# A balanced assignment of tokens to experts: which engine adds up the comparisons of the threshold search

**Trace summary.** One profiled execution on the slowest core, in us unless ns is written; L12 is line 12 of the kernel. 1 busy time (PEld: TensorE's weight loads), 2 busy tenths in 40 slices (PEclk: granted clock), 3 DMA queues, 4 the chain that ended last, 5 costly groups with the idle time before them and its releaser, 6 DMA issues.

```text
span 870.2 us, 15042 instructions
## 1 busy us (share of the span) xinstructions
PE 776.0 (89%) x4837; PEld 663.3 (76%) x4837; DVE 721.0 (83%) x1634; ACT 602.8 (69%) x1240; POOL 345.7 (40%) x460
## 2 busy tenths in 40 slices
PE   6999999999999999521499999999999999899996
PEld 5878888888888887410288888878888888798996
DVE  5589999999999999968889898998989989548441
ACT  2589898899889998410475856757667576685772
POOL 5234666665555547420404304334043240432421
PEclk9999999999999999865599999999999999999999
DMA  7311222222222211010403304123041140411210
GB/s 192 118 41 33 57 58 60 63 59 64 65 60 57 58 41 51 24 49 1 152 1 97 100 1 159 43 79 116 9 159 44 24 159 20 159 43 31 63 37 25
DMA packets 33807, 58.11 MB, mean 67 GB/s; under 512 B 5614, under 2 KB 25538, under 8 KB 33730
## 3 DMA queue, kind: packets, MB, share of 16 engines
q0 software_dynamic: 9216, 28.06, 12.0%
q1 hardware_dynamic: 23554, 28.47, 10.0%
q10 hardware_dynamic: 960, 0.63, 0.2%
HBM read 40.23 MB, written 16.91 MB: 66 GB/s over the span
## 4 chain that ended last, share of the span: by engine, by line
PE 27%; DVE 16%; issue 6%; DMA 5%; POOL 2%; ACT 2%; POOLq 0%; DVEq 0%; ACTq 0%
PE bank L1583 13%; PE bank L1600 12%; DMA hrow<-h_rows,lists 5%; DVE onehot L1200 4%; DVE hlo L1248 2%; POOL hrow L492 1%; DVE above L1104 1%; PE bank L1416 1%; DVE xhat L1256 1%; DVE cnt L1108 1%; DVE nlo L1244 1%; DVE lohot L1185 1%; DVE tokhot L1190 1%; ACT nbT L716 1%; PE bank L1598 1%
## 5 line engine op out<-in xcount | busy, mean ns | idle before, releaser
L492 POOL DMA_INDIRECT hrow<-h_rows,lists x64 | 71.2, 1112 | 241.9 <-DVE lists L1211 222.3
L1600 PE MATMUL bank<-w2hi,hhi 128*128 128x256 f32 x512 | 148.5, 290 | 0.0
L1600 PE MATMUL bank<-w2lo,hhi 128*128 128x256 f32 x512 | 144.6, 282 | 0.0
L1600 PE MATMUL bank<-w2hi,hlo 128*128 128x256 f32 x512 | 144.5, 282 | 0.0
L735 ACT ACTIVATE hf<-bank,b1s 128x512 f32<-128x512 f32 x128 | 87.3, 682 | 79.6 <-DVE hlo L1248 38.4
L1248 DVE TENSOR_TENSOR hlo<-hf,hhi 128x512 fp32r<-128x512 f32 x128 | 87.6, 688 | 53.6 <-ACT hhi L742 52.8
L499 POOL DMA_INDIRECT out_rows<-xhat,lists x64 | 66.7, 1042 | 108.5 <-DVE xhat L1256 93.0
L1410 PE MATMUL bank<-proj,eT 128*128 128x265 f32 (+1 forms) x384 | 99.3, 395 | 1.5 <-DVE r L972 1.5
L1600 PEld LDWEIGHTS bank<-w2hi,hhi 128*128 128x128 f32 x512 | 97.6, 191 | 1.7
L1600 PEld LDWEIGHTS bank<-w2lo,hhi 128*128 128x128 f32 x512 | 97.8, 191 | 1.2
L1600 PEld LDWEIGHTS bank<-w2hi,hlo 128*128 128x128 f32 x512 | 97.5, 190 | 0.0
(11 more groups left out here) (209 smaller groups left out, 1914.3 us busy)
## 6 DMA issues: line engine op xcount, KB each, us to landing
h_rows<-hrow SPq DMA_DIRECT2D x16, 520.0 KB, 3.4
w1s<-in_w SPq DMA_DIRECT2D x8, 1024.0 KB, 5.0
w2s<-in_w SPq DMA_DIRECT2D x8, 1024.0 KB, 8.9
erow<-in_table,row_of POOLq DMA_INDIRECT x64, 3.7
b2s<-in_b SPq DMA_DIRECT2D x8, 128.0 KB, 3.3
hrow<-h_rows,lists POOLq DMA_INDIRECT x64, 3.1
out_rows<-xhat,lists POOLq DMA_INDIRECT x64, 2.7
work<-in_proj ACTq DMA_DIRECT2D x1, 340.0 KB, 3.9
```

Of the source, the lines that this page charges most:

```text
L492: pl.indirect_dma_start(grow[:, kb, s, :], None, h1_rows, which).then_inc(g_rows[kb][s], 16)
L1600: x = mm(banks[2 + s][:, 0:D], h[:, f, a], w[:, f, :], start=False, stop=(f == FC - 1 and n == 2))
```

**Old kernel.**

| what | before |
|---|---|
| median of 3 runs | 870.32 us (869.97 to 872.02) |
| time of the profiled execution | 871.94 us |
| its span | 870.2 us |
| TensorE busy, products | 776.0 us (89%) |
| VectorE busy | 721.0 us (83%) |
| ScalarE busy | 602.8 us (69%) |
| GpSimd busy | 345.7 us (40%) |
| chain of waits | TensorE 27%, VectorE 16%, issue 6%, DMA 5% |

**Reference program.**

```python
def balanced_assignment(scores):
    T, E = scores.shape
    C = T // E
    taken = jnp.zeros((T,), dtype=bool)
    parts = []
    for e in range(E):
        s = jnp.where(taken, -jnp.inf, scores[:, e])
        _, idx = jax.lax.top_k(s, C)
        parts.append(idx)
        taken = taken.at[idx].set(True)
    return jnp.concatenate(parts)

routed = feat[sort_by_expert].reshape(E, C, D)
h = layer_norm(routed, ln_g, ln_b)
h = jax.nn.gelu(jnp.einsum('ecd,edf->ecf', h, w1) + b1[:, None, :])
h = jnp.einsum('ecf,efd->ecd', h, w2) + b2[:, None, :]
out = routed + h
```

**Modification.** A round's comparisons go to TensorE directly. Two products with the matrix of ones, over tiles 0 to 31 and tiles 32 to 63, add into the same 3 or 7 x 32 columns of one PSUM bank. VectorE then sums 32 columns for each candidate out of PSUM, behind the products and not ahead of them, and takes the digit from that float32 sum. The other contents of the bank (ranks, list) move to other columns of it.

```diff
@@ -141,7 +141,7 @@
         masked = sb("masked", [P, NT])
         cand = sb("cand", [P, 7], U32)
         above = sb("above", [P, 7, NT], BF16)
-        cnt = sb("cnt", [P, 7], BF16)
+        cnt = sb("cnt", [P, 7])
         flag = sb("flag", [P, 7])
         digit = sb("digit", [P, 1])
         inc = sb("inc", [P, 3], U32)
@@ -270,6 +270,9 @@
                 stage(e, *which)
 
         LISTS = 4
+        HALF = NT // 2
+        RANKS = 16
+        COUNTS = 512 - 7 * HALF
         JS = NT // LISTS
 
         def wait_after(eng, s, v):
@@ -1103,17 +1106,18 @@
                 c = first[:, :] if v == 0 else cand[:, :].bitcast(F32)
                 ve.tensor_tensor(above[:, 0:n, :], masked[:, :].unsqueeze(1).broadcast_to([P, n, NT]),
                                  c.unsqueeze(2).broadcast_to([P, n, NT]), ALU.is_ge).then_inc(S.above_ready, 1)
-                ve.wait_ge(S.above_ready, STEPS * q + v + 1)
-                with nc.allow_low_precision(reason="counts up to NT are exact in bfloat16"):
-                    ve.tensor_reduce(cnt[:, 0:n], above[:, 0:n, :], AX.X, ALU.add).then_inc(S.cnt_ready, 1)
 
             def take_digit(q, v):
 
                 if q == E - 1:
                     return
+                n = 3 if v == 0 else 7
                 ve.wait_ge(S.cnt_psum, STEPS * q + v + 1)
+                ve.tensor_reduce(cnt[:, 0:n], banks[7][:, COUNTS:COUNTS + n * HALF].rearrange("p (n t) -> p n t", t=HALF),
+                                 AX.X, ALU.add).then_inc(S.cnt_summed, 1)
+                ve.wait_ge(S.cnt_summed, STEPS * q + v + 1)
                 if v == 0:
-                    ve.tensor_scalar(inc[:, :].bitcast(I32), banks[7][:, 0:3], C - 0.5, -1.0, ALU.is_ge, ALU.mult
+                    ve.tensor_scalar(inc[:, :].bitcast(I32), cnt[:, 0:3], C - 0.5, -1.0, ALU.is_ge, ALU.mult
                                      ).then_inc(S.thr_first, 1)
                     ve.wait_ge(S.thr_first, 3 * q + 1)
                     ve.tensor_tensor(inc[:, :], inc[:, :], flips[:, :], ALU.bitwise_and).then_inc(S.thr_first, 1)
@@ -1124,7 +1128,7 @@
                     ve.wait_ge(S.thr_first, 3 * q + 3)
                     ve.tensor_tensor(thr[:, :], thr[:, :], inc[:, 2:3], ALU.bitwise_xor).then_inc(S.thr_ready, 1)
                 else:
-                    ve.tensor_scalar(flag[:, :], banks[7][:, 0:7], C - 0.5, None, ALU.is_ge, ALU.add,
+                    ve.tensor_scalar(flag[:, :], cnt[:, :], C - 0.5, None, ALU.is_ge, ALU.add,
                                      accum_out=digit[:, 0:1]).then_inc(S.flag_ready, 1)
                     ve.wait_ge(S.flag_ready, (STEPS - 1) * q + v)
                     ve.tensor_scalar(inc[:, 0:1], digit[:, :], float(1 << (30 - 3 * v)), None, ALU.mult
@@ -1528,17 +1532,20 @@
                 n = 3 if v == 0 else 7
                 if q == E - 1:
                     return
-                pe.wait_ge(S.cnt_ready, STEPS * q + v + 1)
+                pe.wait_ge(S.above_ready, STEPS * q + v + 1)
                 if v == 0:
                     wait_after(pe, S.listf_ready, q)
-                mm(banks[7][:, 0:n], ones16[:, :], cnt[:, 0:n], start=True, stop=True).then_inc(S.cnt_psum, 1)
+                for h in range(2):
+                    x = mm(banks[7][:, COUNTS:COUNTS + n * HALF], ones16[:, :], above[:, 0:n, h * HALF:(h + 1) * HALF],
+                           start=(h == 0), stop=(h == 1))
+                x.then_inc(S.cnt_psum, 1)
 
             def rank_round(q):
                 wait_after(pe, S.listf_ready, q)
                 pe.wait_ge(S.gteq_ready, 2 * q + 2)
                 g = gteq[:, :, :].rearrange("p g n -> p (g n)")
-                mm(banks[7][:, 128:128 + 2 * NT], later16[:, :], g, start=True, stop=True)
-                mm(banks[7][:, 128 + 2 * NT:128 + 4 * NT], ones16[:, :], g, start=True, stop=True
+                mm(banks[7][:, RANKS:RANKS + 2 * NT], later16[:, :], g, start=True, stop=True)
+                mm(banks[7][:, RANKS + 2 * NT:RANKS + 4 * NT], ones16[:, :], g, start=True, stop=True
                    ).then_inc(S.rank_psum, 1)
 
             def list_piece(q, i):
```

More of the change, by code:

```diff
@@ L222, in tower @@
             score_step scores_saved pool_go dve_go pe_go
-            cand_ready above_ready cnt_ready cnt_psum flag_ready inc_ready thr_ready thr_first
+            cand_ready above_ready cnt_summed cnt_psum flag_ready inc_ready thr_ready thr_first
             masked_ready gteq_ready rank_psum place_steps place_of_ready taken_ready onehot_ready list_psum listf_ready list_ready
@@ L686, in take_list @@
                 wait_after(ac, S.list_ready, q)
-                ac.activation(listf[:, :], banks[7][:, 64:64 + 2 * CT_], ACT.Copy).then_inc(S.listf_ready, 1)
+                ac.activation(listf[:, :], banks[7][:, 0:2 * CT_], ACT.Copy).then_inc(S.listf_ready, 1)
             def round_b2(e):
@@ L1154, in place_tokens @@
                 ve.wait_ge(S.place_of_ready, 1)
-                rk = banks[7][:, 128:128 + 4 * NT].rearrange("p (a g n) -> p a g n", a=2, g=2)
+                rk = banks[7][:, RANKS:RANKS + 4 * NT].rearrange("p (a g n) -> p a g n", a=2, g=2)
                 for g in range(2):
@@ L1549, in list_piece @@
                 for j in range(i * JS, (i + 1) * JS):
-                    x = mm(banks[7][:, 64:64 + 2 * CT_], onehot[:, j // GROUP, :, j % GROUP], tokhot[:, j, :],
+                    x = mm(banks[7][:, 0:2 * CT_], onehot[:, j // GROUP, :, j % GROUP], tokhot[:, j, :],
                            start=(j == 0), stop=(j == NT - 1))
```

**Estimate beforehand.** TensorE, almost without gaps beside the experts, was taken to set the pace. The first search adds 1.4 us and six later searches 4 us (two thirds of roughly 1 us each): about +5 us, 875.3 us, range 867.5 to 880.5.

**Outcome.** The edit hardly moved the run time (+0.46%).

The changed kernel takes 874.72 us (median of 5 runs, 873.99 to 876.44) against 870.74 us (median of 5, 869.97 to 872.02). The ratio is 1.0046 with a 95% interval of 1.0030 to 1.0062: it is slower by 4.0 us. The profiled executions have spans of 873.0 and 870.2 us.

The account below looks back on a forecast made before the run.

Parts of the forecast that it names:

- The round of the first search gets 0.14 us longer, 1.4 us in ten.: First search, before the experts: TensorE needs 0.37 us more, VectorE saves 0.23 us a round; ten rounds add 1.4 us.
- Six counts cost TensorE 0.13 us each, 0.8 us a search.: Later searches, six rounds where TensorE has no gaps: a count costs about 0.25 us instead of 0.12, 0.8 us more.
- The sum behind the last count costs 0.4 us.: End of each later search: the new sum, 0.4 us, stands between count and digit on VectorE's path to the list.
- The first round returns 0.15 us a search.: Later searches: the first round's short sum, which went ahead of the list, returns about 0.15 us.
- The discount of a third: Six later searches: of the roughly 1 us lost in each, two thirds were taken, 4 us.
- The other way, VectorE as the limit, giving 2 us a search back and a time of about 864 us.: With experts, VectorE is the limit; 11 sums 0.23 us shorter return 2 us a search, about 864 us (faster: 0.22).

**Why the prediction was right.**

The forecast was 875.3 us and the measured time is 874.72 us; about 5 us more were forecast and 4.0 us measured. The main cause is the one it named: in each of the six later searches, which run beside an expert's products, the longer counts and the sum behind the last of them bring the finished threshold 1.35 us later after the expert's start (26.2 instead of 24.9 us), 8.1 us over the run. But two of the terms that make up the sum were off, on opposite sides, and their errors nearly cancelled: the main cause was foreseen, and that the number came so close is in part luck.

**The round of the first search gets 0.14 us longer, 1.4 us in ten.** Right: 2.55 us instead of 2.42, 1.26 us in all. The products at the lower clock level took 0.55 us instead of 0.19, the sum of 224 elements 0.39 us where 448 had taken 0.62. With the new form in the first search alone the kernel took 873.35 us, 1.8 us (1.0 to 2.6) more than before.

**Six counts cost TensorE 0.13 us each, 0.8 us a search.** About right: the last count was pushed back by 0.74 us. Beside its neighbours one count cost 0.22 us (forecast 0.25) where the old one cost 0.13 (forecast 0.12), 0.09 us more, and the steps between counts came to 0.09 to 0.13 us, with one step of 0.22 where TensorE waited for a low part that VectorE made behind the later digit. That wait was not in the forecast.

**The sum behind the last count costs 0.4 us.** Too small: it was 0.60, since the two products also take 0.19 us longer to come through. With the new form in the last round alone the threshold came 0.62 us later and the kernel took 875.75 us, 0.47% more. With rounds 5 to 10 together, the late ones, it took 879.46 us, 1.07% more.

**The first round returns 0.15 us a search.** This is the step that failed in size. The short sum of 192 elements leaves VectorE's path from the threshold to the list of tokens whole, 0.38 us, because its replacement is made behind the list. And GpSimd's gathers behind the list then meet VectorE's other work differently, which makes their issues shorter. Neither the second effect nor its size was in the forecast. With the new form in the first round of the later searches alone the kernel took 863.91 us, 0.77% less than before; in four experts' stages the list came 0.38 us earlier after the threshold and the next expert's start 0.94 us earlier after the list. In the changed kernel the new second round takes part of that back, and the lists and the gathers return 5.35 us in all, about 0.9 us for each of the six searches, against the 9.35 us lost ahead of the thresholds (1.26 of them in the first search). Another 0.88 us came back behind the last list, where no search runs, with TensorE's granted clock at the upper level (1.00 over 4 us) where it had fallen to the lower one (0.57 over 4 us).

**The discount of a third** (of roughly 1 us a search "I take two thirds") stood for nothing that the rows showed. It came out near, by luck, because the loss was 1.35 us and the return about 0.9 us a search, each larger than its term (1.2 and 0.15 us).

**The other way, VectorE as the limit, giving 2 us a search back and a time of about 864 us.** Refuted: the shorter sums saved VectorE 17 us of busy time, and with the new form in the six late rounds alone the kernel lost 9 us. A part of VectorE's time does set the end, but the part that lies on the way from the finished threshold to the list and beside the gathers, not the sums where TensorE has no gaps. That the kernel with the first round alone changed took 863.91 us, next to that figure, comes of this other path and is a coincidence.

**What to carry to other kernels.**

A sum moved from ahead of a product to behind it changes place, not only length: price it by what waits at each of its occurrences. Here the same move lost time in the rounds beside a full TensorE and won time in the one round that stood ahead of the list, so that choosing the form by the round, the first alone, was faster than either form throughout. Where two engines meet on one path, a shift of 0.3 us by an unrelated instruction can decide whether they collide; look at the start of each against the other, not at their sums.

**What the runs showed of the hardware.**

An indirect gather or scatter issued by GpSimd took 0.95 to 1.02 us, but one that began while VectorE was in a two-operand operation with both operands in SBUF ended 0.81 to 0.86 us after the end of that operation: 581.69 + 1.46 = 583.15 us against 581.11 + 1.22 = 582.33 us for the subtraction of 1024 elements, and 580.22 + 1.17 = 581.39 us against 579.91 + 0.62 = 580.53 us for the comparison, both in the kernel before. The eight traces hold 297 issues that began at least 0.04 us behind the start of such an operation and with more than 0.2 us of it left; all of them ended 0.81 to 0.89 us after its end and took 1.02 to 1.91 us. One that began just ahead of such an operation was not longer (575.77 us, 0.99 us long, with the subtraction starting at 575.96, in the kernel with the first round alone changed), and one that began in the middle of a sum was not either (578.39 us, 0.95 us long, inside a sum from 578.08 to 578.70, same kernel). VectorE did not pay for an issue that began first: 438 of its comparisons and subtractions began inside one, and they took 0.62 to 0.63 us (comparison of 448), 0.67 to 0.70 us (subtraction of 512) and 1.21 to 1.22 us (of 1024), as they did with no issue near. In the stages of the second to the fifth expert before the change, three of the issues ahead of the last gather were caught so. Moving the first round's sum from ahead of the list to behind it freed them, and the way from the list to the next expert's start became 0.94 us shorter, although the new sum stands in it.

The Trainium skill has this in "SBUF — State Buffer", section "Who interferes with whom": a VectorE instruction with two inputs in SBUF contends with a GpSimd instruction that reads SBUF, the one that starts first holds the shared port for its whole length, and a `tensor_reduce` never contends on trn2. The traces agree where VectorE's instruction starts first, and on the sum, with the numbers above; where GpSimd's issue starts first they do not, since no VectorE operation was held up by one. The same section infers that the writing of descriptors is not held up by a `tensor_tensor`; the issues shown here were, by 0.2 to 0.65 us. That they wait for the reading of the list is argued, not shown.

VectorE's sum out of PSUM in float32 took 0.39 us for 7 x 32 elements and 0.24 to 0.26 us for 3 x 32, which lies on the same line as the sums of bfloat16 out of SBUF (0.62 us for 448 and 0.35 us for 192).
